# Differential attention with experts on one core: q and k parts stored once in DRAM, their rows repeated by twelve loads of each unit in place of four

### What does this kernel compute?

```python
def reference(x, Wqkv, Wproj, lambda_q1, lambda_k1, lambda_q2, lambda_k2,
              W1, b1, W2, b2, W3, b3, Wg, bg):           # x: (4, 512, 256)
    xn = _layernorm(x)
    return x + attention(xn) + experts(xn)

def attention(xn):                                       # 16 heads of 8, causal, T = 512
    q1, k1, q2, k2, v = jnp.split(xn @ Wqkv, [C, 2 * C, 3 * C, 4 * C], axis=-1)   # C = 128
    q1, k1, q2, k2 = (heads(t, 8) for t in (q1, k1, q2, k2))
    v = heads(v, 16)
    lam = exp(dot(lambda_q1, lambda_k1)) - exp(dot(lambda_q2, lambda_k2)) + LAMBDA_INIT
    diff = _causal_sdpa(q1, k1, v) - lam * _causal_sdpa(q2, k2, v)
    diff = diff / jnp.sqrt(jnp.mean(diff * diff, axis=-1, keepdims=True) + EPS)
    return ((1.0 - LAMBDA_INIT) * diff).transpose(0, 2, 1, 3).reshape(B, T, 256) @ Wproj

def experts(xn):                                         # 8 experts, the best 2 of each token
    gate = softmax(xn @ Wg + bg)
    topv, topi = jax.lax.top_k(gate, 2)
    h = gelu(einsum('bsd,ndh->nbsh', xn, W1) + b1)       # H = 512
    h = gelu(einsum('nbsh,nhf->nbsf', h, W2) + b2)
    eo = einsum('nbsf,nfd->nbsd', h, W3) + b3
    return einsum('nbsd,bsn->bsd', eo, comb(topv, topi))
```

### What does the change do?

The stacks hold each of the three parts once, as lines over the tokens of a head and dimension. A unit's load makes the repeated groups: for q the first part three times, the second twice, the third once, for k the parts 0 to 2, 0 to 1 and 0, each by a DMA of its own and for each half: twelve DMAs where there were four. The two heads of a unit that share partitions now lie in adjacent rows of DRAM, so that a line of the load covers both; for that GpSimd reorders the columns of the weights of q and k once at the start, and TensorE waits for it ahead of the projections.

```diff
--- before.py
+++ after.py
@@ -75,8 +75,9 @@
     SCALE = 1.0 / math.sqrt(HD)
     VW = VD + 1
 
-    Q_IN = (slice(0, 3), slice(3, 5), slice(5, 6))
-    K_IN = (slice(1, 6, 2), slice(0, 5, 4), slice(2, 3))
+
+
+    LOADS = ((0, 3), (3, 2), (5, 1))
 
     def scratch(name, shape, dtype):
         return nc.dram_tensor(name, shape, dtype).ap()
@@ -84,8 +85,9 @@
 
 
 
-    q_stack = scratch("q_stack", [2, B * NH, HD, GROUPS, T], BF16)
-    k_stack = scratch("k_stack", [2, B * NH, HD, GROUPS, T], BF16)
+
+    q_parts = scratch("q_parts", [2, 3, B * NH * HD, T], BF16)
+    k_parts = scratch("k_parts", [2, 3, B * NH * HD, T], BF16)
     xn_rows = scratch("xn_rows", [N + P, D], F32)
     slot_rows = scratch("slot_rows", [P * (NT + 1), 2], F32)
     sums = scratch("sums", [N + P, D], F32)
@@ -247,6 +249,8 @@
 
         x_in = [sem(f"x_in{b}") for b in range(B)]
         w_in = sem("w_in")
+        wqk_here = sem("wqk_here")
+        wqk_ready = sem("wqk_ready")
         consts = sem("consts")
         ln = sem("ln")
         ve_ready = sem("ve_ready")
@@ -368,6 +372,9 @@
         EARLY = [range(f * NG // 4, (f + 1) * NG // 4) for f in range(4)]
 
 
+        wqk_in = shared[:, 0:KC * 2 * D].rearrange("p (k n) -> p k n", k=KC)
+
+
         turned = V_BANK[:, :].rearrange("p (g e) -> p g e", e=32)
 
         B_LAST = [max(n for n, g in enumerate(B_GROUPS) if g[0] == kb) for kb in range(KB)]
@@ -417,7 +424,7 @@
             names = "abcd"[:len(v.shape) - 3]
             return v[:, bass.ds(j, 1)].rearrange(f"p o y {' '.join(names)} -> p (o y) {' '.join(names)}")
 
-        W_IN = 16 * (3 + 1 + 4 + 3 + 1)
+        W_IN = 16 * (2 + 1 + 4 + 3 + 1)
         CONSTS = 20
         RT_STEPS = 42
 
@@ -433,7 +440,7 @@
                 sp.dma_start(x_all[:, b * KB:(b + 1) * KB, :], xv[b]).then_inc(x_in[b], 16)
                 if b == 0:
                     wq = Wqkv.rearrange("(k p) n -> p k n", p=P)
-                    sp.dma_start(wqk, wq[:, :, 0:2 * D]).then_inc(w_in, 16)
+                    sp.dma_start(wqk_in, wq[:, :, 0:2 * D]).then_inc(wqk_here, 16)
                     sp.dma_start(wvg[:, :, 0:D], wq[:, :, 2 * D:3 * D]).then_inc(w_in, 16)
                     sp.dma_start(wvg[:, :, D:D + NE], Wg.rearrange("(k p) n -> p k n", p=P)
                                  ).then_inc(w_in, 16)
@@ -442,13 +449,18 @@
                 if not (isinstance(i, int) and 4 * i + r < 4):
                     sp.wait_ge(exp_done, 2 * NG * (4 * i + r - 3) + 3)
                 def heads(stack, s):
-                    return row(stack[r % 2].rearrange("(g s j) d c n -> s g (d c) j n", s=2, j=2)[s],
+                    return row(stack[r % 2].rearrange("c (g s d j) n -> s g c d (j n)", s=2, j=2, d=HD)[s],
                                2 * i + r // 2)
 
                 for s in range(2):
-                    rows = slice(64 * s, 64 * s + STACK)
-                    sp.dma_start(q_ring[rows, r, :, :], heads(q_stack, s)).then_inc(unit_in[r], 16)
-                    sp.dma_start(k_ring[rows, r, :, :], heads(k_stack, s)).then_inc(unit_in[r], 16)
+                    q_rows, k_rows = heads(q_parts, s), heads(k_parts, s)
+                    for c, (first, count) in enumerate(LOADS):
+                        rows = slice(64 * s + first * HD, 64 * s + (first + count) * HD)
+                        sp.dma_start(q_ring[rows, r, :, :].rearrange("p j n -> p (j n)"),
+                                     q_rows[c].unsqueeze(0).to_broadcast([count, HD, 2 * T])
+                                     ).then_inc(unit_in[r], 16)
+                        sp.dma_start(k_ring[rows, r, :, :].rearrange("p j n -> p (j n)"), k_rows[0:count]
+                                     ).then_inc(unit_in[r], 16)
 
             def put_max(i, r):
 
@@ -480,12 +492,10 @@
             n = 0
             for b in range(B):
                 for f in range(4):
-                    stack = (q_stack, k_stack)[f % 2][f // 2][b * NH:(b + 1) * NH]
-                    stack = stack.rearrange("h d g n -> (h d) g n")
+                    stack = (q_parts, k_parts)[f % 2][f // 2]
                     for c, ready in enumerate((part0, part1, part2)):
                         sp.wait_ge(ready, n + 1)
-                        to = stack[:, (Q_IN, K_IN)[f % 2][c]]
-                        sp.dma_start(to, parts[:, n % 4, c, :].unsqueeze(1).to_broadcast(list(to.shape))
+                        sp.dma_start(stack[c, b * NH * HD:(b + 1) * NH * HD], parts[:, n % 4, c, :]
                                      ).then_inc(stacked[n % 4], 16)
                     n += 1
                 if b == 1:
@@ -585,6 +595,11 @@
             pool.memset(vbuf[:, v_words:], 0.0).then_inc(rings_set, 1)
             pool.memset(v_all[:, :, :, :, VD:VW], 1.0).then_inc(rings_set, 1)
             pool.dma_start(slot_rows.rearrange("(p j) c -> p j c", p=P), no_slot).then_inc(slot_zero, 16)
+            pool.wait_ge(wqk_here, 16)
+            for k in range(KC):
+                pool.tensor_copy(wqk[:, k, :].rearrange("p (g d j) -> p g d j", j=2, d=HD),
+                                 wqk_in[:, k, :].rearrange("p (g j d) -> p g d j", j=2, d=HD)
+                                 ).then_inc(wqk_ready, 1)
             pool.wait_ge(w_in, W_IN)
 
 
@@ -1172,7 +1187,7 @@
 
                 t, c0, heads, w = A_GROUPS[g]
                 if g == 0:
-                    pe.wait_ge(unit_in[r], 16 * 4 * (i + 1))
+                    pe.wait_ge(unit_in[r], 16 * 4 * len(LOADS) * (i + 1))
                 pe.wait_ge(s_read, NG * (4 * i + r) + g + 1)
                 pair = pairs_ps[g % 2]
                 halves = [slice(64 * s, 64 * s + 64) for s in range(2)]
@@ -1193,6 +1208,7 @@
             n = 0
             nv = 0
             transposes(0)
+            pe.wait_ge(wqk_ready, KC)
             for b in range(B):
                 pe.wait_ge(xnT_ready, KC * (b + 1))
                 for f in range(4):
```

### What did one profiled run look like?

The page is one execution under the profiler, slowest core; times in us unless marked ns, Lnnn a source line. Parts: engine busy times, 40 slices in busy tenths (PEclk is TensorE's granted clock), DMA queues, the critical chain, the costliest instruction groups (busy, mean ns, idle before and its releaser), DMA issues.

```text
span 682.5 us, 17755 instructions
## 1 busy us (share of the span) xinstructions
PE 612.6 (90%) x5570; PEld 435.2 (64%) x5571; DVE 383.5 (56%) x649; ACT 340.8 (50%) x861; POOL 336.8 (49%) x555
## 2 busy tenths in 40 slices
PE   1999569999999999998588999999999999999991
PEld 0455334444444444443278999999999999999980
DVE  4576889999999999997455332222323323222210
ACT  1333248888888888888512333333333333333330
POOL 5234136677667767767733344444344444444321
PEclk9999769999999999999798999999999999999996
DMA  6569723233243333323483121222211211222214
GB/s 196 184 197 305 252 60 95 88 107 109 63 127 80 112 83 112 109 63 104 141 303 100 24 31 31 38 38 31 38 31 31 38 31 31 38 36 33 31 17 138
DMA packets 56699, 62.70 MB, mean 92 GB/s; under 512 B 8251, under 2 KB 48939, under 8 KB 56646
## 3 DMA queue, kind: packets, MB, share of 16 engines
q1 hardware_dynamic: 46838, 51.69, 24.5%
q0 software_dynamic: 8736, 10.43, 9.5%
q10 hardware_dynamic: 1104, 0.32, 0.2%
HBM read 39.84 MB, written 24.33 MB: 94 GB/s over the span
## 4 chain that ended last, share of the span: by engine, by line
PE 65%; DVE 17%; issue 5%; DMA 4%; ACT 3%; SPq 2%; ACTq 1%; DVEq 1%; POOL 1%; POOLq 0%
PE pair L1350 30%; DVE mx L938 11%; PE bank L1373 10%; PE bank L1245 6%; PE bank L1233 4%; PE pair L1182 3%; PE bank L1202 3%; ACT shared L820 2%; PE pair L1329 2%; PE bank L1254 1%; PE pair L1188 1%; DMA wproj_sb<-in_L_attn_Wproj 1%; PE bank L1343 1%; DMA k_stack<-big 1%; DVE mparts L945 1%
## 5 line engine op out<-in xcount | busy, mean ns | idle before, releaser
L820 ACT ACTIVATE shared<-bank 128x512 f32<-128x512 f32 (+2 forms) x384 | 180.6, 522 | 31.9 <-PE bank L1233 28.1
L938 DVE TENSOR_REDUCE mx<-pair 128x4 f32<-128x512 f32 (+2 forms) x192 | 191.9, 1041 | 5.6 <-PE pair L1188 3.3
L868 ACT ACTIVATE d_all<-pair,b12T 128x128 f32<-128x128 f32 x312 | 89.3, 369 | 150.7 <-PE pair L1350 150.7
L1350 PE MATMUL pair<-d_all,x_all 128*128 128x128 f32 x1248 | 145.7, 275 | 0.0
L1350 PEld LDWEIGHTS pair<-d_all,x_all 128*128 128x128 f32 x1248 | 142.4, 192 | 0.3 <-ACT d_all L868 0.2
L1123 DVE COPY d_all<-bank 128x256 f32<-128x256 f32 x39 | 16.6, 425 | 174.3 <-PE bank L1343 174.3
L665 POOL TENSOR_SCALAR_AFFINE_SELECT shared<-shared 128x512 f32<-128x512 f32 x128 | 81.0, 634 | 58.5 <-ACT shared L820 53.6
L1245 PE MATMUL bank<-shared,vbuf 128*32 128x512 f32 (+3 forms) x1024 | 89.9, 445 | 2.2 <-POOL shared L665 0.6
L718 POOL DMA_INDIRECT sums<-d_all,idx x39 | 62.2, 1596 | 46.9 <-ACT d_all L875 28.0
L1373 PE MATMUL bank<-shared,d_all 128*128 x312 | 77.8, 392 | 0.0
L1182 PE MATMUL pair<-big 48*128 48x384 bf16 (+3 forms) x512 | 68.6, 306 | 9.0 <-DVE mx L938 6.3
(11 more groups left out here) (162 smaller groups left out, 653.1 us busy)
## 6 DMA issues: line engine op xcount, KB each, us to landing
big<-in_L_ffn_W SPq DMA_DIRECT2D x20, 512.0 KB, 3.7
big<-q_stack SPq DMA_DIRECT2D x64, 96.0 KB, 2.3
big<-k_stack SPq DMA_DIRECT2D x64, 96.0 KB, 2.4
shared<-in_L_ffn_W SPq DMA_DIRECT2D x8, 512.0 KB, 7.9
q_stack<-big SPq DMA_DIRECT2D x8, 384.0 KB, 3.3
k_stack<-big SPq DMA_DIRECT2D x8, 384.0 KB, 3.3
x_all<-in_L_attn_x SPq DMA_DIRECT2D x4, 512.0 KB, 9.1
q_stack<-big SPq DMA_DIRECT2D x8, 256.0 KB, 3.3
```

The costliest lines, as they stand in the source:

```text
L820: act.activation(pt[kb][:, 2 * h + c0:2 * h + c0 + heads, :], src, ACT.Exp, scale=SCALE).then_inc(exp_done, 1)
L868: ins = act.activation(hT[layer][:, q, c, :], bank[2 * layer + q][:, c * P:(c + 1) * P], ACT.Gelu, bias=b12T[:, bass.ds((layer * NE + e) * ...
L938: dve.tensor_reduce(mx[:, r % 2, :, c0:c0 + heads, t], src, X, ALU.max).then_inc(s_read, 1)
L1350: mm = pe.matmul(o[:, c * P:(c + 1) * P], w[:, k * H + c * P:k * H + (c + 1) * P], rows[:, k, :], start=(k == 0), stop=(k == chunks - 1))
```

### What were the times without the change?

| what | value |
|---|---|
| median of 3 runs | 683.95 us (683.36 to 685.68) |
| the profiled execution, time | 684.22 us |
| its span, granted clock of TensorE | 682.5 us, 0.967 |
| busy: PE, DVE, ACT, POOL | 90%, 56%, 50%, 49% |
| DMA queue of SyncE, ACT (hardware) | 24.5% of 16 engines |
| loads of q and of k, as the page lists them | x64 each, 96.0 KB, 2.3 and 2.4 us to landing |
| attention stage, 92 to 335 us | PE busy 227.18, DVE 219.56, ACT 201.08 of 243 us; DMA share 0.33 |

### What did the forecast say?

The prediction took SyncE's issue order, closed in a circle with TensorE's first matmul, to bound the kernel, however idle the DMA engines. It summed 684 + 90 (loop) + 7 (ahead of it) = 781 us and predicted 780 us, 744 to 812.

### What happened to the run time?

Run time went up by 33.8%.

The changed kernel takes 914.31 us (median of 4 runs, 913.47 to 921.05) against 683.99 us (4 runs) before: a ratio of 1.3384, 95% interval 1.3344 to 1.3425, or 230 us slower. Its profiled span is 911.7 us at a mean granted clock of 0.846. Of the kernels of the experiments, the one with four loads ran ten times, the others once each; the kernel before, run beside them, took 685.15 us (median of 13).

What follows compares the result with a forecast made beforehand.

Steps and rivals of the forecast that it cites:

- The circle: Attention loop: puts, loads, landing, first matmul, turn, puts close on themselves; period 10.85 us for 7.37, about 3.3 us in 29 steps, 95 us.
- the price of an issue: SyncE's loads of q and k: 0.48 us each, hardly moved by the number of lines; 0.40 gives about 750 us, 0.55 about 805.
- The landing: Last load of a unit in the loop: lands 2.4 us after its issue; if small loads land at 2.1 us, 86 us.
- The prologue: Ahead of the loop: 36 loads for 12 hold up the stores by 11.5 us, shorter stores return some 4; 7 us net.
- The rival: SyncE's loads: issue time follows the number of lines, 0.16 us for a quarter or fewer; 680 us, chance of faster 0.02.

### Why was the prediction right in direction and wrong in size?

The prediction was slower by 96 us, 780 us in a range of 744 to 812. Measured were 914.31 against 683.99 us, 230 us slower.

**The circle was right, and it is the main cause.** SyncE's order puts the maxima of a unit first, then a unit's loads; the next step's first matmul needs these loads; and the next puts need that step's turn of the maxima. Before the change the last load was issued 2.8 to 3.1 us before the first matmul of the next step and landed in 2.4 us in the median, so only 0.4 to 0.7 us were spare, and more time in issuing than that goes into the step. After it, the 29 steps that load took 14.99 us in the mean from puts to puts, where they had taken 7.59: that is 215 of the 230 us, and the stage ahead of the loop is 14. The changed kernel's TensorE waited 144.4 us in 29 waits for the loads of k, one for each step that loads, while the DMA engines were busy for 0.17 of the loop. With the loads of k issued by ScalarE, same bytes and forms, the kernel took 825.93 us: 88 us less. With four loads a unit and all the rest of the change kept (other values, since rows weren't repeated) it took 682.90 us, 0.9968 of the time before (0.9954 to 0.9981). So the main cause of the loss is the eight added issues of each unit in SyncE's order, at a price that for eight of the twelve is about twice that of the old ones.

**The step that failed is the price of an issue.** The prediction took 0.48 us from one start to the next, read from back-to-back loads of the kernel before, and supposed that it would hold for any load. It does for the old form: with each old load only cut in three the kernel took 774.48 us (+89 us), at 0.30 to 0.38 us an issue and 0.47 us from start to start, which is close to the predicted 780. But the new loads of 24 and 16 rows, eight of the twelve, gather their rows from three or two blocks. They took 0.66 to 0.82 us each, and all twelve 0.77 us in the mean from start to start. Read from adjacent rows instead (which are other values), in the same number, sizes and destinations, they took 0.32 to 0.37 us and the kernel 768.61 us, 146 us less than the changed one. The loss is thus some 85 to 89 us for the number of issues and some 146 us for the form of their source.

The step means of these two kernels say where the 146 us lie. From the first to the last issue it is 8.47 against 5.21 us (95 us in 29 steps), from the last issue to the first matmul 2.54 against 1.71 us (24 us), from there to the next puts 2.21 against 1.61 us (17 us, the clock's), and the first puts start at 90.65 against 81.19 us (9 us).

**The terms of the step**, predicted against measured in the step from 304.38 to 319.76 us:

| piece of the circle | predicted us | measured us |
|---|---|---|
| puts, to the first load's issue | 1.7 | 1.81 (304.38 to 306.19) |
| first to last load's issue | 5.3 | 8.41 (306.19 to 314.60) |
| last issue to the first matmul | 2.4 | 2.82 (314.60 to 317.42) |
| first matmul to the turn of the maxima | 0.94 | 1.72 (317.42 to 319.14) |
| turn to the next puts | 0.56 | 0.62 (319.14 to 319.76) |
| step | 10.85 | 15.38 |

The predicted pieces add up to 10.85 with their rounding. The issues are 3.1 us of the 4.5 us missed here. This step is one of the longer: the means over the 29 steps that load are 1.76, 8.47 and 2.54 us, then 2.21 us from the first matmul to the next puts, 14.99 us together, so the issues are 3.2 of 4.1 us. The prediction's own 3.3 us more a step fit a step before of about 7.5 us; against the 7.37 us that it names, which is the shortest, its 10.85 would be 3.48 us more.

The next in size is the clock: the two groups of scores and what stands between them took 0.78 us longer. TensorE stood idle for 4.74 us ahead of them, and its granted clock in them (317.42 to 319.43 us) was 0.50, the level of 1.2 GHz, where it had been 1.00, that of 2.4 GHz, in the same work before (206.37 to 207.54). Over the loop it was 0.75 where it had been 0.98. The prediction carried the matmuls over at their old speed.

**The landing** was right in size for the changed kernel. The prediction took 2.4 us, with 2.1 as a chance for small loads; from the last issue to the first matmul the mean was 2.54 us, and the last loads landed in 2.04 to 3.19 us in the steps between 150 and 350 us. That it was not shorter belongs to the form as well. With the rows ordered by dimension first and copy second, which leaves the dear issues at 0.72 to 0.78 us but gives the source a slowest dimension of 8 in place of 3 or 2, the last loads landed in 1.53 to 1.73 us and the kernel took 872.48 us, 42 us less. The steps of the two kernels account for it: from the last issue to the first matmul 1.70 against 2.54 us is 24 us in 29 steps, and from there to the next puts 1.79 against 2.21 us is 12 us, since only 8 of the 29 steps, in place of 23, ran their first matmuls at the slow speed; ahead of the loop it is 2 us. The Trainium skill, DMA: Bandwidth & Descriptors, section "Why a DMA increments its semaphore by 16 and not by 1", says that a DMA is spread over the largest number of engines up to 16 that divides the slowest dimension of both sides. By that rule the changed kernel's loads of 24 and 16 rows use 3 and 2 engines, those with the dimension first 8. The traces agree: the semaphore that a unit's loads raise was written by DMAs 64 times a unit in the changed kernel, 108 times with the dimension first and 152 times with adjacent rows. That is what 3, 2 and 8 engines for 24, 16 and 8 rows, 8 for each, and 12, 16 and 8 give, if each engine writes once and a load on fewer than 16 engines is written for once more. So the number of engines goes with the landing, but it does not set the price of the issue: on 8 engines 24 rows cost 0.78 us and 8 rows 0.29 us.

**The prologue** was put at 7 us net and cost 14: the first puts moved from 76.23 to 90.65 us. The 36 loads there took 45.09 to 68.51 us, 0.65 us each, where twelve had taken 5.73 us. The same price of the form is behind it: with adjacent rows as the source the first puts started at 81.19 us. The stores ahead of these loads did end earlier, by the 4 us forecast (45.09 in place of 49.17 us to the first load).

**The rival**, that issue time follows the number of lines and a small load costs 0.16 us, is refuted: loads of 8 rows cost 0.29 to 0.31 us, little less than 48 rows cost (0.33 to 0.38).

**What stays open** is which property of the source makes an issue dear. The runs exclude the size of a load, repetition within it, and the number of members in its slowest dimension. Working out the address is not it either: the loads ahead of the loop, at fixed addresses, were as dear (0.74 to 0.79 us for most of 24 rows). Rows that aren't at one stride, and slowest dimensions of unequal size on the two sides, always came together in the loads, and were not tried apart. The puts of the maxima point at the second without isolating it, as they go from SBUF to SBUF: each takes 16 partitions at one stride into 2 partitions, and costs 0.66 us (median of 64 in the kernel before) for 4 KB.

### What carries over to other kernels?

Find the engine that issues, and follow its order through the chain of waits: where issue, landing and first use close a circle with the next step, each added issue costs its full time in every step once the spare time is used up, though the DMA engines are mostly idle and the bytes of the loads are the same. Price an issue by its form, not by its size: take the duration from a row whose source and destination are shaped as the new ones will be, and where there is none, measure it first. Moving issues to another engine helps only as far as that engine has time ahead of its own urgent work; six issues of 4.19 us ahead of a copy on ScalarE took back much of what they gave.

### What did the runs show of the hardware?

- The time of an issue depends on the form of its source: in the steps shown 24 rows in three blocks took 0.77 to 0.82 us, 24 adjacent rows 0.32 to 0.34 us, 48 adjacent rows 0.33 to 0.38 us, 8 rows 0.29 to 0.31 us, all on SyncE and from DRAM.
- The same loads issued by ScalarE cost 0.76 to 0.77, 0.68 and 0.38 to 0.39 us in the chain of waits, for 24, 16 and 8 rows, those of 8 rows somewhat more than on SyncE. The Trainium skill, Perfetto Trace Analysis, section "What 'DMA-bound' means", reads such a window on an issuing engine as the generation of descriptors and not as data movement; the trace agrees: the last load of the step shown took 0.30 us on SyncE and landed 2.68 us after its start, and the DMA engines were busy for 0.17 of the loop.
- The spread over engines showed in the landing and not in the issue: from the last issue to the first matmul it took 2.54 us in the mean with loads of 24 and 16 rows on 3 and 2 engines, 1.70 us with all on 8, 1.71 us with them on 12 and 16.
- Idle time came back on the matmuls: with TensorE waiting in each step the granted clock of the loop was 0.75 and the mean of the scores' matmuls 410 ns, against 0.98 and 306 ns before. Over the whole span the clock was 0.967 before, 0.93 in the two kernels at 769 and 774 us, 0.89 at 826 us, 0.86 at 872 us and 0.85 in the changed one. A step whose matmuls of the scores ran at 1.2 GHz took 2.32 to 2.34 us from the first of them to the next puts, one at 2.4 GHz throughout 1.49 to 1.50 us.
